# Diffusing v from a folded v instead of projecting a folded x, with tokens ordered by mirrored quarters

**Profile.** The page is one execution under the profiler, slowest core; times in us unless marked ns, Lnnn a source line. Parts: engine busy times, 40 slices in busy tenths (PEclk is TensorE's granted clock), DMA queues, the critical chain, the costliest instruction groups (busy, mean ns, idle before and its releaser), DMA issues. The chain is left out here.

```text
span 2840.9 us, 41353 instructions
## 1 busy us (share of the span) xinstructions
PE 2720.8 (96%) x14360; PEld 1830.7 (64%) x14360; DVE 1729.6 (61%) x3134; ACT 1599.8 (56%) x2825; POOL 465.8 (16%) x333
## 2 busy tenths in 40 slices
PE   6899999999999999999999978999999999999998
PEld 5446556556556546556555536788888888888886
DVE  6655665565566566556655624656666666666665
ACT  2555665665665665665665654545555555555553
POOL 4122223322322222322222231000000000000000
PEclk9999999999999999999999998999999999999999
DMA  4121123212212212222131140001010100100000
GB/s 117 38 46 53 25 53 89 46 39 83 46 53 68 46 53 68 46 69 71 28 94 35 46 156 30 1 38 38 8 37 7 37 22 29 37 7 37 7 22 15
DMA packets 40499, 130.51 MB, mean 46 GB/s; under 512 B 6777, under 2 KB 16129, under 8 KB 35073
## 3 DMA queue, kind: packets, MB, share of 16 engines
q1 hardware_dynamic: 36112, 112.59, 14.6%
q0 software_dynamic: 4208, 15.73, 2.1%
HBM read 43.89 MB, written 33.55 MB: 27 GB/s over the span
## 5 line engine op out<-in xcount | busy, mean ns | idle before, releaser
L1478 DVE TENSOR_REDUCE row_max<-bank 128x1 f32<-128x512 f32 x1024 | 657.6, 685 | 401.8 <-PE bank L830 391.5
L1234 ACT ACTIVATE prob<-bank 128x512 f32<-128x512 f32 x1024 | 556.7, 596 | 251.2 <-PE bank L881 248.3
L863 PE MATMUL bank<-prob,v 128*32 128x512 f32 x2048 | 494.0, 603 | 0.0
L863 PE MATMUL bank<-prob,ones 128*32 128x512 f32 x2048 | 493.4, 603 | 0.0
L830 PE MATMUL bank<-stack 96*128 96x512 f32 x1024 | 392.7, 451 | 15.3 <-DVE row_max L1478 6.4
L881 PE MATMUL bank<-stack 98*128 98x512 f32 x1024 | 377.9, 438 | 22.0 <-ACT prob L1234 12.0
L1969 ACT ACTIVATE z<-z,norm_shift,norm_scale 128x512 f32<-128x512 f32 x256 | 199.5, 779 | 265.9 <-DVE h_lo L2019 261.5
L1958 ACT ACTIVATE z<-z,norm_shift,norm_scale 128x512 f32<-128x512 f32 x256 | 199.3, 778 | 231.1 <-DVE h_lo L2004 166.4
L830 PEld LDWEIGHTS bank<-stack 96*128 96x128 f32 x1024 | 185.4, 189 | 221.3 <-issue 138.1
L2004 DVE TENSOR_TENSOR h_lo<-z,h_hi 128x512 fp32r<-128x512 f32 x256 | 176.7, 690 | 230.9 <-ACT h_hi L1960 230.8
L881 PEld LDWEIGHTS bank<-stack 98*128 98x128 f32 x1024 | 187.0, 190 | 137.2 <-ACT prob L1234 64.2
(11 more groups left out here) (238 smaller groups left out, 4503.0 us busy)
## 6 DMA issues: line engine op xcount, KB each, us to landing
stack<-qk_parts SPq DMA_DIRECT2D x192, 256.0 KB, 4.9
xin<-x SPq DMA_DIRECT2D x8, 1024.0 KB, 5.7
x<-x SPq DMA_DIRECT2D x8, 1024.0 KB, 5.0
tokens_after_attention<-x SPq DMA_DIRECT2D x8, 1024.0 KB, 3.9
x_normed<-tokens_normed SPq DMA_DIRECT2D x8, 1024.0 KB, 4.8
tokens<-tokens_after_attention SPq DMA_DIRECT2D x8, 1024.0 KB, 4.8
out<-tokens POOLq DMA_DIRECT2D x16, 512.0 KB, 3.2
normed_sum_over_batches<-xn_padded POOLq DMA_DIRECT2D x7, 1024.0 KB, 12.0
```

What stands on the lines that cost most here:

```text
L863: last = pe.matmul(O[half][col:col + HD, :], ones[:, 0:HD] if i else v[:, t, h * HD:(h + 1) * HD], prob[:, u % 4, ab, :], start=t == 0, st ...
L1234: act.activation(prob[:, u % 4, ab, :], T[ab].tile[:, :], ACT.Exp, scale=HEAD_SCALE)\
L1478: dve.tensor_reduce(mx[:, h % 2, t, half:half + 1], M[MAX_BANK[(h, t, half)]].tile[:, :], AXX, ALU.max).then_inc(M[MAX_BANK[(h, t, half)]] ...
```

**Timings so far.**

| what | value |
|---|---|
| time, median of 3 runs (lowest to highest) | 2842.91 us (2841.36 to 2847.22) |
| time of the profiled execution | 2842.5 us |
| its span | 2840.9 us |
| granted TensorE clock, mean of the span | 0.986 of full speed (2.4 GHz) |
| busy over the span: TensorE | 2720.8 us (96%) |
| VectorE | 1729.6 us (61%) |
| ScalarE | 1599.8 us (56%) |
| GpSimd | 465.8 us (16%) |
| busy in the stretch 380 to 440 us (60.00 us): TensorE, VectorE, ScalarE, GpSimd | 58.82, 36.89, 38.71, 14.63 us |
| the same in the stretch 0 to 60 us | 34.58, 36.08, 15.95, 29.50 us |

**Task.**

```python
qkv = jnp.einsum('bchw,oc->bohw', gn(x), qkv_w) + qkv_b
attn = softmax(q @ k.T / sqrt(hd)); attn_out = attn @ v
for _ in range(3):
    v_diff = L_hat @ v_diff          # starts from v
out = alpha * attn_out + (1 - alpha) * v_diff
x = x + einsum('bchw,oc->bohw', out, proj_w) + proj_b
```

**Change tried.** The tokens of the normed x are written in the order of four mirrored quarters (the rows of the lower quarters and the columns of the right quarters run backwards), so that mirrored positions have the same place in each quarter. q, k, v and the attention work on that order; the residual is added back in the order of the rows. The folded v is then sums and differences of tiles of v: GpSimd makes it from v after the turn, ScalarE and VectorE split it, and the diffusions stand in units 4 to 7, in the banks of the row scores. The projection of the folded x, and the folding and splitting of x, are gone. The row scores of a pair are spread over its units in another way.

```diff
-FIRST_QUAD_AT = dict(zip((34, 36, 38, 42), QK))
+FIRST_QUAD_AT = dict(zip((34, 36, 37, 42), QK))
...
-UNFOLD_ROWS_AT = {0: 0, UNITS: 1}
-UNFOLD_COLUMNS_AT = {NT: 0, UNITS + 1: 1}
+FOLD_V_AT = {1: 0, 2: 1}
+VF_HI_AT = {3: 0, 5: 1}
+VF_LO_AT = {3: 0, 5: 1}
+DIFFUSE_AT = dict(zip((4, 5, 6, 7), ((0, 0), (0, 1), (1, 0), (1, 1))))
+UNFOLD_ROWS_AT = {8: 0, 14: 1}
+UNFOLD_COLUMNS_AT = {9: 0, 16: 1}
...
+SPLIT_AT = {18: 0, 19: 1}
 XL_AT = {UNITS + NT: 0, UNITS + NT + 1: 1}
-
-FOLD_ROWS_AT = {2 * UNITS: 0, 2 * UNITS + 1: 1}
-FOLD_COLUMNS_AT = {2 * UNITS + NT: 0, 3 * UNITS: 1}
-FOLD_HI_AT = {3 * UNITS + 4: 0, 3 * UNITS + 6: 1}
-FOLD_LO_AT = {3 * UNITS + NT: 0, 3 * UNITS + NT + 1: 1}
...
-ROW_HALVES = (("3010", "0000", "0111", "0001", "0230", "0200", "2010", "0000", "0032", "0010", "0000", "0000", "0300", "0302", "0000", "0000"),
...
+ROW_HALVES = (("3000", "1100", "1110", "0011", "0000", "2120", "2001", "0100", "0032", "0000", "0000", "0010", "2000", "0300", "2000", "0000"),
...
             def turn(b, post, ahead):
                 if ahead:
-                    T[1].wait_drained(sp, b, ("fold", 3))
+                    M[MAX_BANK["diffuse", 1, 1]].wait_drained(sp, b, ("diffuse", 1, 1))
                     load(b + 1)
...
+            def fold_v(b, c):
+
+                if c == 0:
+                    for g in (2, 3):
+                        T[g % 2].wait_drained(pool, b, ("v", g))
+                    pool.wait_ge(mix_made, FREE + b * 4)
+                up, down = v[:, 0:NT // 2, c * P:(c + 1) * P], v[:, NT // 2:NT, c * P:(c + 1) * P]
+                half = half_folded[c][:, :, :, :].rearrange("p a u n -> p (a u) n")
+                pool.tensor_tensor(half[:, 0:NT // 2], up, down, ALU.add).then_inc(v_half_folded, 1)
+                pool.tensor_tensor(half[:, NT // 2:NT], up, down, ALU.subtract).then_inc(v_half_folded, 1)
+                pool.wait_ge(v_half_folded, (b * CT + c + 1) * 2)
+                sides = half_folded[c][:, :, :, :].rearrange("p (y x) u n -> p y x (u n)", x=2)
+                whole = folded[c][:, :, :, :].rearrange("p (y x) u n -> p y x (u n)", x=2)
+                for k, op in enumerate((ALU.add, ALU.subtract)):
+                    pool.tensor_tensor(whole[:, :, k], sides[:, :, 0], sides[:, :, 1], op).then_inc(v_folded, 1)
...
-            def project_fold(b, a):
-                if a == 0:
-                    pe.wait_ge(fl_made, (b + 1) * CT)
-                T[a % 2].wait_free(pe, b, ("fold", a))
-                for u in range(FT):
-                    n = slice((a * FT + u) * P, (a * FT + u + 1) * P)
-                    last = three(T[a % 2].tile[:, u * C:(u + 1) * C],
-                                 [(foldh[:, k, n], foldl[:, k, n], wh[:, k, 2 * C:], wl[:, k, 2 * C:]) for k in range(CT)], 0)
-                last.then_inc(T[a % 2].ready, 1)
-
             def diffuse(b, c, s):
-                if c == 0 and s == 0:
-                    for a in (2, 3):
-                        T[a % 2].wait_drained(pe, b, ("fold", a))
-                T[s].wait_free(pe, b, ("diffuse", c, s))
+                use = M[MAX_BANK["diffuse", c, s]]
+                if s == 0:
+                    pe.wait_ge(vfl_made, b * CT + c + 1)
+                use.wait_free(pe, b, ("diffuse", c, s))
...
                 if with_post:
                     for j in range(4):
                         project_v(b, j)
-                    for j in range(4):
-                        project_fold(b, j)
-                    for j in range(4):
                         project_mix(b - 1, j // 2, j % 2)
-                        diffuse(b, j // 2, j % 2)
-                for g in (2, 3):
-                    T[g % 2].wait_drained(pe, b, ("v", g))
...
+                    if n in DIFFUSE_AT:
+                        diffuse(b, *DIFFUSE_AT[n])
...
             def split_normed(b, c):
-                act.wait_ge(xn_made, b * CT + c + 1)
-                act.activation(xh[:, c, :], xin[:, c, :], ACT.Copy).then_inc(xh_made, 1)
+                act.wait_ge(xn_made, (b + 1) * CT)
+                grid = xin[:, :, :].rearrange("p c (y x) -> p c y x", y=H)
+                for q in (2 * c, 2 * c + 1):
+                    act.activation(xh[:, :, quarter(q)].rearrange("p c (y x) -> p c y x", y=HH), mirrored(grid, q), ACT.Copy).then_inc(xh_made, 1)
...
-            def vf_hi(b, a):
...
+            def vf_hi(b, c):
+                act.wait_ge(v_folded, (b * CT + c + 1) * 2)
+                act.activation(vf_h[c][:, :, :, :], folded[c][:, :, :, :], ACT.Copy).then_inc(vfh_made, 1)
...
-            def vf_lo(b, a):
...
+            def vf_lo(b, c):
+                dve.wait_ge(vfh_made, b * CT + c + 1)
+                dve.tensor_tensor(vf_l[c][:, :, :, :], folded[c][:, :, :, :], vf_h[c][:, :, :, :].bitcast(F32), ALU.subtract).then_inc(vfl_made, 1)
...
+            def add_mix(tile, half, m):
+
+                grid = x2[:, m, :].rearrange("p (y x) -> p y x", y=H)
+                for right in range(2):
+                    to = mirrored(grid, 2 * half + right)
+                    last = dve.scalar_tensor_tensor(to, tile[:, quarter(right)].rearrange("p (y x) -> p y x", y=HH), pb[:, m:m + 1], to,
+                                                    ALU.add, ALU.add)
+                return last
...
                     mix_on(dve, b - 1, 1, 1)
-                    for j in range(4):
-                        vf_lo(b, j)
-                        if j == 0:
-                            mix_lo_on(dve, b - 1, 1, 1)
-                    for half in range(2):
-                        residual(b - 1, half)
+                    residual(b - 1, 0)
+                    mix_lo_on(dve, b - 1, 1, 1)
+                    residual(b - 1, 1)
```

More of the change, by code:

```diff
@@ L79 @@
              (34, 35, 37, 38), (40, 41, 43, 44), (45, 46, 47, 48), (49, 51, 53, 54))
+FIRST_NORM_AT = 0
 LAST_NORM_AT = 55
@@ L90, in put @@
         at[who].setdefault(n, []).append((stage, j))
-    for ln, n in ((0, 0), (1, LAST_NORM_AT)):
+    for ln, n in ((0, FIRST_NORM_AT), (1, LAST_NORM_AT)):
         for half in range(2):
@@ L265, in attention_phase @@
         xl, _ = under("xn_lo", [P, CT, N], F32R)
-        ysum, ysum_at = under("y_folded_or_parities", [P, 2, CT, N // 2])
-        foldh = over("fold_hi", [P, CT, N], F32R, ysum_at)
-        foldl = over("fold_lo", [P, CT, N], F32R, xin_at)
+        ysum, _ = under("y_parities", [P, CT, 2, N // 2])
         split, _ = under("mix_parts", [P, 2, CT, N], F32R)
@@ L282, in attention_phase @@
         _, room_at = sb_at("room", [P, 6 * N])
-        vf = [over(f"v_folded_{part}", [P, 4, FT, C], F32R, room_at + k * 8192) for k, part in enumerate(("hi", "lo"))]
         prob = over("prob", [P, 4, 2, HALF], F32, room_at)
@@ L286, in attention_phase @@
         den = over("denominators", [P, N], F32, room_at + 20480)
+        half_folded, folded, vf_h, vf_l = (
+            [over(f"{name}{c}", [P, 4, FT, P], dt, at + first) for c, at in enumerate((room_at + 16384, xin_at))]
+            for name, dt, first in (("v_half_folded", F32, 0), ("v_folded", F32, 4096), ("v_folded_hi", F32R, 0), ("v_folded_lo", F32R, 4096)))
         raw_w = over("expert_w_raw", [P, E, 3, CT, C], F32, expert_w_at + 4 * E * 3 * CT * C)
@@ L398, in max_keys @@
                             count += 1
+                        if place == BETWEEN and pair == 1 and u in DIFFUSE_AT:
+                            MAX_BANK[("diffuse", *DIFFUSE_AT[u])] = count % 3
+                            keys[count % 3].append(("diffuse", *DIFFUSE_AT[u]))
+                            count += 1
                         for r in halves:
@@ L408, in score_keys @@
                 keys[g % 2].append(("v", g))
[L409 to L413, removed]
             for n in range(ALL_UNITS):
@@ L442, in attention_phase @@
         xl_made = sem("xl_made")
-        fold_made = sem("fold_made")
-        fh_made = sem("fh_made")
-        fl_made = sem("fl_made")
+        v_half_folded = sem("v_half_folded_made")
+        v_folded = sem("v_folded_made")
+        vfl_made = sem("vfl_made")
         qkh_made = sem("qkh_made")
@@ L491, in attention_phase @@
         dve_front = sem("dve_norm_chain")
-        rows_folded = sem("rows_folded")
         pool_unfold = sem("pool_unfold_chain")
@@ L496, in unit_of, with quarter, mirrored @@
             return u // NT, u % NT
+        def quarter(q):
+            return slice(q * HH * HW, (q + 1) * HH * HW)
+        def mirrored(grid, q):
+            down, right = divmod(q, 2)
+            rows = slice(H - 1, HH - 1, -1) if down else slice(0, HH)
+            columns = slice(W - 1, HW - 1, -1) if right else slice(0, HW)
+            return grid[..., rows, columns]
         def half_leaving(n):
@@ L638, in split_normed @@
             def split_normed(b, c):
[L639 to L644, removed]
+                grid = xin[:, :, :].rearrange("p c (y x) -> p c y x", y=H)
+                for q in (2 * c, 2 * c + 1):
+                    pool.wait_ge(xh_made, b * 4 + q + 1)
```

(109 more changed lines are left out.)

**After the run.** Run time went down by 1.1%.

The changed kernel takes 2813.58 us (median of 4 runs, 2810.13 to 2814.60), beside 2842.14 us for the kernel before (4 runs). The ratio is 0.9894, with a 95% interval of 0.9877 to 0.9911: 28.6 us or 1.1% faster. The profiled execution took 2814.6 us, its span is 2813.0 us.

The account below looks back on a forecast made before the run. The prediction took TensorE to set the pace, without gaps at the turn between images. It summed 42 us off seven turns plus 2 on the first image less 9 of waits, 35 us: 2808 us, range 2792 to 2830.

Parts of the forecast that it names:

- Waits at the turn: Between images, last output projections wait for the last attended half: 1 to 1.5 us of TensorE waits per turn.
- The folding on GpSimd: After the turn, eight operations of 1.285 us, 10.3 us per image; first 128 channels early, second just in time, little waiting.
- 4.8 to 5.8 us on a pair of units: Time per pair in the loop, putting unit 4 10 to 12 us after the turn and unit 6 later still.
- The strongest way to a slower kernel: Diffusions and variance queued behind GpSimd's folding wait about 8 us in each of eight images: 2863 us; slower overall 0.06.
- The first image: Gain of only about 2 us: its preparation waits on other engines and its diffusions now fall into the loop.
- 42 us off the turns: Projection of the folded x removed at seven turns between images, 6.0 us of TensorE work each.
- 9 given back: TensorE waits at the turns between images, 1 to 1.5 us per turn, 9 us in all.

**Why the prediction was right in its direction and size, and which step missed.**

**The main cause.** At the turn between two images TensorE has no gaps, and the change takes 48 matmuls of 128x256 off it, which had cost 6.0 us a turn. The turn shrank from 23.3 to 12.1 us; of these 11.2 us, 5.5 came back in units 4 to 7 as diffusions, which leaves 5.7 us a turn and 40 us in seven. With 48 matmuls put back at each of the seven turns, and all else as changed, the turn grew by 5.0 us and the kernel took 2843.75 us, 1.0017 of the kernel before (interval 1.0005 to 1.0028), beside 0.9894 without them. So the removed work is the whole gain. The new spread of the row scores, taken back alone, left the time at 0.9901 of before (0.9874 to 0.9927): it is no part of the gain that can be measured in the time of the kernel.

**Waits at the turn.** The forecast set aside 1 to 1.5 us of waits per turn for the last output projections. The timeline shows about 0.7 us: 0.5 us of gaps in front of two of them and 0.2 us behind; of the work put back, too, 0.7 us a turn fell into waits. The reason was right, the size about twice too big.

**The folding on GpSimd.** It was forecast that the first 128 channels would be folded long before their diffusions and the second just in time. The first part was so: folded by 1476.57 us, with the first diffusion at 1482.85. The second had more room than forecast: folded by 1482.66 and split by 1488.06 us, with its diffusions at 1492.53. The narrowest step was the split of the first channels, which ended 1.35 us before its diffusion. No diffusion waited. (The forecast put 4.8 to 5.8 us on a pair of units; the rows it names show only the 5.8. Unit 4 came 11.3 us after unit 0, inside the 10 to 12 us forecast.) The strongest way to a slower kernel, 8 us of waits an image behind the folding, did not come about.

**The first image: the step that missed.** It was put at a gain of 2 us; its end, the start of the second image, came 6.9 us later than before (247.09 beside 240.19 us). The preparation did shrink, by 6.9 us, and the diffusions moved into the loop cost 5.8 us, which alone would leave a gain of about 1 us. What the forecast put at nothing is another 8 us lost in that image's units. TensorE's granted clock falls in three later stretches of it (0.72, 0.86 and 0.81, where the kernel before has 1.00), and in front of the last TensorE waits 2.21 us for a DMA instead of 1.04 us.

Two measurements bear on the cause of these 8 us, and together they leave no single one. The removed projections and diffusions had kept TensorE occupied in the preparation, and without them its granted clock fell to 0.50 of 2.4 GHz from 54 to 66 us. With matmuls that nobody reads filling the preparation the clock stayed at 1.00 there, at the loop's start and at two of the three later places; the first four units took 10.6 instead of 13.6 us, the wait for the DMA was 1.10 us, and the first image ended 6.3 us sooner, at 240.75 us. The Trainium skill, page "TensorE: Matmul & The Clock Gate", section "What's actually happening", says that "the default state is throttled, and activity releases the throttle"; the preparation agrees, 0.50 with 19 matmuls in 12 us and 1.00 with 71. But with the old spread of the row scores put back, and the preparation still at the low clock (0.61, then 0.50 up to the loop's start), the first image ended at 240.80 us: the second of the three drops and the long wait for the DMA were gone. And the kernel before starts its loop at a low clock as well (0.53 from 73.6 to 80.8 us). So the low clock of the preparation did not cost the 8 us by itself. The loss came where the low clock and the new spread stood together; how the two bring about the later drops and the wait is not shown. In the time of the whole kernel neither can be told: 0.9898 of before (0.9876 to 0.9920) with the filling and 0.9901 (0.9874 to 0.9927) with the old spread, beside 0.9894.

**What was not in the sum at all.** In the later images' units more than the diffusions came back: 47.6 us in seven images, of which 38.5 us are diffusions (7 x 5.5). Part of the other 9 us is a stretch of about 3.5 us at half clock at unit 16 of an image, where the kernel before had the same order and the same wait for a DMA at full clock; it costs about 1.4 us in each of the three images that have it. In the third image 3.1 us went with a wait of 1.94 us for a DMA and half clock behind it, in the seventh 1.3 us with a wait of 0.97 us at full clock. The kernel before has such losses too, 3.7 us in its fifth image. With the work put back at the turns the units of the third to seventh image took 187.3 to 187.6 us instead of 188.6 to 190.4 us, and the half clock was gone. Behind the last attention the kernel after was 4.1 us shorter, though nothing is changed in the experts; one stretch of 20 us there has the same TensorE busy time but a clock of 1.00 where before had 0.83 (kernel before, then after):

```profile
1760.00:1780.00 20.00, 18.32 (x67) 13.23 (x67) 11.05 (x18) 11.22 (x17) 0.00 (x0) 0.83 0.00 0
```

```profile
1736.00:1756.00 20.00, 18.31 (x81) 13.70 (x81) 12.80 (x21) 11.29 (x17) 0.00 (x0) 1.00 0.00 0
```

These 4.1 us are luck: in the three other kernels with the changed order (work put back, preparation filled, old spread) the same part took 1161.3 to 1162.0 us, as before the change.

**The sum.** Forecast: 42 us off the turns, 2 off the first image, 9 given back, so 2808 us. The profile has about 40 off the turns and diffusions, waits at the turn included, 6.9 lost on the first image, 9 lost in later units and 4.1 won in the tail, together 28. That 2813.58 us lies near 2808 us and inside 2792 to 2830 is in part luck: the first image was mis-sized by 9 us, only about 5 of the 9 us set aside for waits came at the turn, and of the 9 us lost in the later units, which were not in the sum, the tail happened to balance 4.1.

What stays open is why the clock falls at one place and not at another, at unit 16 in some images and not in others: the runs show that it comes and goes when only what lies ahead of it changes. It differs between executions of one kernel as well: thirteen of the kernel before took from 2832.93 us, at a mean clock of 0.989, to 2844.40 us, at 0.985. Differences of a few us between two traces, such as those of the tail and of the units, are therefore not safely the change's.

**What to carry to other kernels.**

Where TensorE's matmuls follow each other without a gap, work taken off it comes off the time at its spacing (0.12 us for each of these matmuls), and work that moves among other matmuls keeps its price there. Before removing matmuls from a stage that another engine limits, look at the granted clock of that stage and of the one behind it: the removed work may have been what kept the clock at its upper level, and the next stage can pay (here the loop's first four units took 13.6 us, and 10.6 us with matmuls that nobody reads put into the preparation). A busy share does not show this, since slow matmuls are busy for longer; the count of matmuls beside the granted clock does.

**What the runs showed of the hardware that was not expected.**

Filling 12 us of the preparation with matmuls that nobody reads also removed drops of the clock 50 and 75 us later (0.72 at 114 to 120 us and 0.86 at 138 to 150 us became 1.00), in units whose instructions were the same; at 138 to 150 us even the wait ahead of the drop was the same, 0.57 us for a row maximum, and 0.56 us in the filled kernel, where no drop followed. A drop in one stretch of a trace is thus not settled by that stretch's own instructions.

GpSimd and VectorE slowed each other at the turn before the eighth image: the two last folding operations took 3.52 us together where VectorE's split of v ran beside them for 2.03 us, and the pair alike of the first channels took 2.54 us. The next split of v took 1.23 us:

```profile
1479.47 2.03 DVE L1446 TENSOR_TENSOR v_folded_lo<-v_folded,v_folded_hi 128x1024 fp32r<-128x1024 f32 x1 [0.19 <-ACT v_folded_hi L1187]
...
1486.83 1.23 DVE L1446 TENSOR_TENSOR v_folded_lo<-v_folded,v_folded_hi 128x1024 fp32r<-128x1024 f32 x1 [0.20 <-ACT v_folded_hi L1187]
```

Which of them took longer went with which began first. At the third image's turn VectorE's split began 0.08 us before GpSimd's operation (469.86 and 469.94 us): the split took 1.23 us, and GpSimd 2.30 us for what took it 1.27 us at the turn before the eighth.
